# Asking for the key-tile stores between the two row loads of a round, not behind both

## The diff under test

In the first period the requests for stores move into the loop over the two loads of a round. Behind each load two stores are asked for: behind the first the last tile of one group of four and the first tile of the next, behind the second the two tiles after these. Five stores in place of four are left for the end.

```diff
+                    def store_keys(g):
+                        m, c = g // 4, g % 4
+                        sp.wait_ge(k_copied, g + 1)
+                        sp.dma_start(kT_dram[2 * c:2 * c + 2, :, m, :].rearrange("b p c -> p b c"),
+                                     k_stage[:, g % 4, :].rearrange("p (b c) -> p b c", b=2)).then_inc(k_stored[g % 4], 16)
+
                     def load_rows(i, values=False):
                         for u in range(2):
                             sp.wait_ge(hc_ready, 4 * (NS * s + 2 * i + u) + 1)
                             sp.dma_start(bc[:, u], src[bass.ds(2 * i + u, 1)].broadcast_to([P, 2, CC]))\
                               .then_inc(bc_loaded[u], 16)
+                            if s == 0 and i:
+                                for g in range(4 * i + 2 * u - 5, 4 * i + 2 * u - 3):
+                                    if g >= 0:
+                                        store_keys(g)
 ...
                     for i in range(1, NS // 2):
                         load_rows(i)
-                        for g in range(4 * (i - 1), 4 * i):
-                            store_keys(g)
-                    for g in range(4 * (NS // 2 - 1), 4 * (NS // 2)):
+                    for g in range(4 * (NS // 2) - 5, 4 * (NS // 2)):
                         store_keys(g)
```

## The computation

```python
def step(h, inp):                       # first block, over time
    x_t, dt_t, B_t, C_t = inp
    h = (1.0 + A[None] * dt_t[..., None]) * h + (B_t[:, None, :] * dt_t[..., None]) * x_t[..., None]
    return (h, jnp.sum(C_t[:, None, :] * h, axis=-1))
...
kv = context @ w_kv                     # second layer's cross attention
k, v = jnp.split(kv, 2, axis=-1)
attn = jax.nn.softmax(jnp.einsum('bqhd,bkhd->bhqk', q * SCALE, k), axis=-1)
```

## Baseline

| what | value |
|---|---|
| median of 3 runs | 2081.97 us (2080.33 to 2083.69) |
| profiled execution | 2079.56 us, span 2077.8 us |
| TensorE busy | 1724.4 us (83%) |
| VectorE busy | 1479.5 us (71%) |
| ScalarE busy | 953.2 us (46%) |
| GpSimd busy | 362.8 us (17%) |
| row loads (`bc`) | 64, of 512 KB, median 4.9 us to landing |
| key stores (`kT_dram`) | 32, of 256 KB, median 5.5 us to landing |

### One profiled run, no edit

The page is one execution under the profiler, slowest core; times in us unless marked ns, Lnnn a source line. Parts: engine busy times, 40 slices in busy tenths (PEclk is TensorE's granted clock), DMA queues, the critical chain, the costliest instruction groups (busy, mean ns, idle before and its releaser), DMA issues. The chain is left out here.

```text
span 2077.8 us, 42933 instructions
## 1 busy us (share of the span) xinstructions
PE 1724.4 (83%) x13103; PEld 1091.5 (53%) x13103; DVE 1479.5 (71%) x4098; ACT 953.2 (46%) x3204; POOL 362.8 (17%) x301
## 2 busy tenths in 40 slices
PE   6998899998999888769465888888699888975995
PEld 2333455545555444446232556555466666664885
DVE  5888788868885899533688587877566666740776
ACT  3553355525553455212376566556455554521220
POOL 0553054404551255100000000000000000003111
PEclk9999999999999899955687789999899999976998
DMA  5343133312331122020580000000011111004330
GB/s 212 99 121 104 44 89 89 86 48 69 96 89 34 31 61 58 3 71 1 154 196 0 1 2 0 0 0 1 1 59 45 40 61 40 1 1 122 116 116 9
DMA packets 79279, 123.05 MB, mean 59 GB/s; under 512 B 17806, under 2 KB 49935, under 8 KB 75600
## 3 DMA queue, kind: packets, MB, share of 16 engines
q1 hardware_dynamic: 77360, 117.68, 19.4%
q0 software_dynamic: 1824, 4.21, 0.6%
HBM read 89.31 MB, written 31.24 MB: 58 GB/s over the span
## 5 line engine op out<-in xcount | busy, mean ns | idle before, releaser
L1796 POOL TENSOR_TENSOR scan_out<-scan_out,bc 128x512 f32<-128x512 f32 x256 | 324.8, 1270 | 519.7 <-DVE gs L1268 390.8
L1308 DVE TENSOR_TENSOR_SCAN scan_out<-gbank,dbx 128x512 f32<-128x512 f32 x256 | 313.2, 1223 | 12.8 <-ACT gbank L771 1.7
L1934 PE MATMUL ybank<-scan_out,ident 128*128 128x512 f32 x512 | 284.4, 638 | 39.1 <-POOL scan_out L1796 38.0
L1895 PE MATMUL cbank<-gs,a_part 128*128 128x8 f16 x5120 | 174.9, 167 | 29.8 <-DVE gs L1300 21.9
L1272 DVE TENSOR_TENSOR dbx<-um,bc 128x504 f32<-128x504 f32 x256 | 175.8, 687 | 13.6 <-ACT hstate L781 13.3
L771 ACT ACTIVATE gbank<-ee,a_coef 128x504 f32<-128x504 f32 x256 | 174.5, 682 | 8.2 <-issue 4.5
L805 ACT ACTIVATE s_cur<-cbank 128x16 f32<-128x16 f32 x256 | 47.1, 184 | 277.9 <-PE cbank L1895 277.9
L1895 PEld LDWEIGHTS cbank<-gs,a_part 128*128 128x128 bf16 x5120 | 153.8, 98 | 38.2 <-DVE gs L1300 32.2
L1815 POOL DMA_INDIRECT xs_dram<-x_row,pos_u x16 | 15.7, 981 | 861.9 <-DVEq L1733 857.3
L1888 PEld LDWEIGHTS cbank<-pparts,identb 128*128 128x128 bf16 x768 | 68.0, 102 | 186.4 <-issue 169.3
L1934 PEld LDWEIGHTS ybank<-scan_out,ident 128*128 128x128 f32 x512 | 79.0, 193 | 114.1 <-POOL scan_out L1796 110.5
(11 more groups left out here) (288 smaller groups left out, 3502.0 us busy)
## 6 DMA issues: line engine op xcount, KB each, us to landing
bc<-bcd SPq DMA_DIRECT2D x64, 512.0 KB, 4.9
w<-in_w SPq DMA_DIRECT2D x11, 1024.0 KB, 4.9
xs_dram<-no_row SPq DMA_DIRECT2D x1, 8995.0 KB, 56.8
kT_dram<-x_row SPq DMA_DIRECT2D x32, 256.0 KB, 5.5
v_dram<-v_stage SPq DMA_DIRECT2D x32, 256.0 KB, 4.4
x_kT<-kT_dram SPq DMA_DIRECT2D x8, 1024.0 KB, 4.9
x_v<-v_dram SPq DMA_DIRECT2D x8, 1024.0 KB, 4.9
v_ctx<-in_ctxT SPq DMA_DIRECT2D x32, 128.0 KB, 4.4
```

Of the source, the lines that this page charges most:

```text
L1308: dve.tensor_tensor_scan(hh[:, u % 2].rearrange("p b t -> p (b t)"), gbank[u % 2][:, :], dbx[:, u % 2].rearrange("p b t -> p (b t)"), 0.0, ...
L1796: pool.tensor_tensor(hc[:, u % 2, :], hh[:, u % 2].rearrange("p b t -> p (b t)"), bc[:, u // 4, 1, :], ALU.mult).then_inc(hc_ready, 1)
L1895: ins = pe.matmul(cbank[u % 2][:, m * B:(m + 1) * B], a_parts[a][:, k, m * P:(m + 1) * P], gs2[:, g, k * B:(k + 1) * B], start=False, stop ...
L1934: pe.matmul(ybank[u % 4][:, :], ident[:, :], hc[:, u % 2, :], start=False, stop=True, skip_group_check=True).then_inc(hc_used, 1)
```

## On the chip

The kernel needs nearly the same time, 0.38% less.

With 8 runs of each kernel the median is 2075.47 us after the change (2070.04 to 2081.29) and 2083.27 us before (2078.59 to 2087.13). The ratio is 0.9962, with a 95% interval of 0.9945 to 0.998: the kernel is 4 to 11.5 us faster, 7.9 us by the ratio itself.

A forecast was written before the change was run, and what follows sets the result against it. VectorE was taken to set the pace in the first scan period. The sum was 2082 less about 11.5 us of VectorE's waiting, giving 2070.5 us, between 2066 and 2076.

The forecast's parts named there:

- The waits would go: First scan period: all seven ScalarE waits for stores should go, saving about 11.5 us of the 11.8 us VectorE waited.
- The loads would bear two more stores behind them: First load of each round: used 5.7 us after its request, median landing 4.9 us, so some 0.8 us is left.
- the risk that it named: Stores push load landings from 4.9 to 6.7 us; VectorE waits 14 us, kernel near 2084.5 us; no separate chance given.
- The stages behind would simply move forward: Stages after the scan follow from its end, so the whole kernel gains the scan's about 11.5 us.

## Review

### Why the prediction was right

**The cause.** The measured gain comes from one store in each round. ScalarE copies the first key tile of a group into a buffer that the store of the tile four before has to empty, and before the change that store was asked for behind the second row load, some 3.5 us before the copy was due, and 5.6 us before the copy could start. With that store alone moved ahead, behind the first load, the kernel is 0.9945 of before (11.5 us faster) and the first period ends at 177.99 us instead of 189.98. With the stores split as one and three but that one left in its late place, ScalarE waits 14.1 us in seven rounds and the time is 1.001 of before. With a fifth buffer and the stores all together as they were, the kernel is 0.9946 of before. So neither the spreading of the stores nor less crowding of transfers explains anything: a late buffer does.

**The waits would go.** The prediction said that all seven waits of ScalarE, and with them 11.5 us of VectorE's idle time, would vanish. In the trace after there is no wait for a store; the waits of VectorE for ScalarE fall from 13.3 us in 9 to 2.1 us in 2, both from 50 to 205 us, and the period ends 10.95 us earlier, though it began 0.37 us later: the scan became 11.3 us shorter where 11.5 us were forecast.

The Trainium skill says under "Optimization Strategy" of "Perfetto Trace Analysis" that the same gap repeating on the engine that should be saturated can mean too little SBUF or PSUM for the next tile, and names the buffer count. The trace agrees: a gap of up to 1.8 us stood once in each of seven rounds on VectorE, and one more buffer removed it as well as the earlier request did.

**The loads would bear two more stores behind them.** They had 0.8 us to spare by the prediction, and the risk that it named was a load that lands late. It didn't come: the median landing was 4.8 us after against 4.9 before, and VectorE waits for no load.

**The stages behind would simply move forward.** This is the loosest step. The predicted time was 2070.5 us and the measured one 2075.47, near the top of the range of 2066 to 2076 us that was given: the scan gave the 11 us, the whole kernel 7.9 us (4 to 11.5). The two profiled executions even end the other way round, 2077.8 us of span before and 2079.5 after. Most of that goes with the clock that TensorE was granted later: one stretch of the attention stage of equal work took 121.1 us at a mean clock of 0.89 in the profiled execution of before and 129.5 us at 0.78 after, which is 8.4 of the 12.7 us by which the lead shrank. The lower clock isn't a price of the change: with the scan as slow as before (the run that left the one store late) the same stretch took 129.6 us at 0.78. Against that execution the changed kernel is 11.7 us ahead at the end of the scan (184.2 against 195.9 us at VectorE's 177th instruction) and 10.3 us ahead at the end (spans of 2079.5 and 2089.8 us). So the lead lasts, and the executions differ among themselves by several us on top of it. Of the eight executions after the change, the three with a mean granted clock of 0.90 took 2070.0 to 2073.0 us and the five with 0.89 took 2074.5 to 2081.3 us; the 15 executions of the kernel before that were timed beside the experiments spread over the same clocks, with 2083.3 to 2086.4 us at 0.90 and 2085.0 to 2093.1 us at 0.89. Whether the 3 us between 10.95 and 7.9 are more than that scatter isn't settled: 10.95 us lie inside the interval, and the two other kernels without the wait (that store alone moved, and five buffers) measured 11.5 and 11.3 us. In absolute time the three kernels are close, 2075.47, 2075.41 and 2077.45 us; the kernel before read 2083.27 us beside the first and 2086.41 us beside the other two.

### What to carry to other kernels

Where one queue takes loads and stores in program order, look at which buffer each store frees and when it is next written; here only the store whose buffer was wanted first had to go early, and one more buffer did the same. A wait of 2 us on an engine that is half idle (ScalarE, 46% busy) is worth nearly its full length if the pacing engine's next input stands behind it in that engine's order: seven such waits came to 13.0 us here, and the scan became 11.3 us shorter without them. When the change is 0.5% of the time, compare stages of the two traces on the same instruction and not the ends of one execution each: the ends differed here by 1.7 us in the wrong direction.

### What the runs showed of the hardware

A longer stall can cost more than its length. With ScalarE's stalls near 2 us TensorE's matmuls waited at most 1.8 us at a time, and its granted clock stayed at 2.4 GHz (1.00 from 77 to 97 and from 117 to 137 us of the kernel before). With the one store asked for last, ScalarE's stalls reached 5.0 us and the waits of TensorE's matmuls 4.7 us, and the mean clock of these two stretches fell to 0.83 and 0.91 of 2.4 GHz, part of each being granted at 1.2 GHz. ScalarE's waits for stores grew by 12.1 us (13.0 to 25.1) and its waits for TensorE's late key tiles by 16.4 us (4.6 to 21.0), and the period grew by 26.1 us where 10 us had been worked out. The Trainium skill states under "What's actually happening" of "TensorE: Matmul & The Clock Gate" that the throttled clock is the default and activity releases it; the fall after these waits agrees with that.

The granted clock also differs between executions of the same work. The stretch of the attention stage took 121.1 us in one of the six profiled executions and 129.5 or 129.6 us in the five others, with the same instructions of VectorE; what decides it isn't shown.
